# Five 16-row transfers added to ScalarE's DMA queue at the start of a fused attention and feed-forward kernel

## The chip, the cores and the metric

The kernel runs on 8 cores of one Trainium2 chip, one program per core, with no exchange between the cores. The metric is the device time in microseconds of the slowest core. Before the change it is 78.93 us, the median of 3 runs (78.5 to 79.28).

## The reference

The input is `x`, 4 sequences of 1024 tokens by 256. The reference is one pre-norm block of two layers, all in float32:

```
x = x + GLA(layernorm(x))                 # 4 heads, keys 64 wide, values 128 wide
x = x + (gelu(n @ U1 @ V1 + b1) @ U2) @ V2 + b2      # n = layernorm(x), ranks 64, 1024 hidden
GLA: q, k, v, g = x@Wq, x@Wk, x@Wv, x@Wg;  gate = log_sigmoid(x@w1@w2 + b) / 16
     o_t = sum over s <= t of (q_t . decay(s..t) k_s) v_s   (decay from the running sum of gate)
     out = (o / rms(o) * norm_w * silu(g)) @ Wo
```

## The kernel before

Each core owns 512 tokens, half a sequence, as four tiles of 128 tokens (`x_own`). It also reads the other 512 tokens of the first half in reversed order (`x_pre`, zeros for the cores that own a first half). From these it computes the recurrent state at its own border itself. Matmuls of the first part are done in split precision: each operand is a high and a low part, and three products are summed.

All streams are written out by hand, one block for each engine, and ordered by semaphores.

SyncE's block issues all the large loads in one fixed order on its queue: the four `x_pre` tiles in four transfers of 128 KB (`load_tokens(PRE, x_pre)`), `wk` (256 KB), `x_own` in two transfers of 256 KB, `wq` (256 KB), `wv` and `wg` (512 KB each), `wo`, and the feed-forward weights. Then it waits for the results and stores them.

ScalarE's block first preloads its table, then issues one load of its own queue: `pack[:, :]`, the small weights (161.5 KB). Its next instruction waits for that load, and makes the high parts of the two gate weights (L392, L393) and two small vectors (L394, L395). Then it waits for `wk`, makes `wk_hi` (L389), and only then takes the transposed prefix tokens out of PSUM (`take_xT(PRE)`, L331).

VectorE's block begins with `norm_moments(PRE, ...)` (L474, L477), which waits for each `x_pre` transfer. GpSimd makes the reciprocal roots (L272, L274). VectorE normalises (L489). TensorE, after 20 warm-up products of zeros (L930), transposes the normalised tokens (L706), and multiplies with `wk_hi` (L739). VectorE's later work in this stretch, in its order: low parts of the transposed prefix (L497) between the moments of the own tokens (L474 on `x_own`), then the shift of the own normalisation. The own tokens are normalised by ScalarE (L336), transposed, and the low-rank gate of the prefix is taken out (L340, L502). L727, `gate_z(PRE)`, is the first product that needs all of this. From there on the streams hold all data that they need next, up to the last store.

A DMA transfer adds 16 to its semaphore when it is complete. Every load here has a semaphore of its own.

Of the kernel before, what the change touches and what calls it, by code (L numbers as in the profile page):

```python
# [27 lines left out]
P = 128  # L28
# [29 lines left out]
def build(nc, x_own, x_pre, small, wq_d, wk_d, wv_d, wg_d, wo_d, u1_d, v1_d, b1_d, u2_d, v2_d, b2_d, out):  # L58
    with ExitStack() as ctx:
        def sb(name, *shape, dtype=F32):  # L60
            return ctx.enter_context(nc.sbuf_tensor(name, list(shape), dtype))
# [5 lines left out]
        def sem(name):  # L67
            return ctx.enter_context(nc.semaphore(name))
# [21 lines left out]
        split = {n: parts(n, *t.shape) for n, t in raw.items() if n != "wo"}  # L90
        out_bias = sb("out_bias", P, D)
        ident, causal, zeros = sb("ident", P, P), sb("causal", P, P), sb("zeros", P, P)
        neg_half, eps, eps_sum = sb("neg_half", P, HEADS), sb("eps", P, 2), sb("eps_sum", P, HEADS)


# [59 lines left out]
            for n in ("stats_done", "mv_done", "var_done", "rstd_done", "xn_done", "xT_ps", "xT_hi", "xT_lo"))  # L155
        low_ps, low_hi, low_done = ([sem(f"{n}_{g}") for g in BOTH] for n in ("low_ps", "low_hi", "low_done"))
        z_ps, soft_done = ([sem(f"{n}_{g}") for g in BOTH] for n in ("z_ps", "soft_done"))
        neg_done, norm_scaled = sem("neg_done"), sem("norm_scaled")
        after_zero, after_done, e_after_done = sem("after_zero"), sem("after_done"), sem("e_after_done")
        cum_done, eb_done, enb_done, fade_done = map(sem, ("cum_done", "eb_done", "enb_done", "fade_done"))  # L160
# [53 lines left out]
        @block.sync  # L214
        def _(sp):
            def load_tokens(g, src):
                n = NT // len(x_in[g])
                for h, arrived in enumerate(x_in[g]):
                    js = slice(h * n, (h + 1) * n)
                    sp.dma_start(x[g][:, js, :], src[:, js, :]).then_inc(arrived, 16)  # L220

            def load(name, dst, src):
                sp.dma_start(dst, src).then_inc(in_of[name], 16)

            load_tokens(PRE, x_pre)
            load("wk", raw["wk"][:, :, :], wk_d)
            load_tokens(OWN, x_own)
            load("wq", raw["wq"][:, :, :], wq_d)
            load("wv", raw["wv"][:, :, :], wv_d)
            load("wg", raw["wg"][:, :, :], wg_d)  # L230
            load("wo", raw["wo"][:, :, :], wo_d)
            load("v1", v1[:, :, :], v1_d)
            load("u1", u1[:, :, :], u1_d)
            load("b1", b1[RF:, :, :], b1_d)
            load("u2", u2[:, :, :], u2_d)
            load("v2", v2[:, :], v2_d)
            load("b2", out_bias[:, :], b2_d.to_broadcast([P, D]))
            for j in range(NT):
                sp.wait_ge(res_done, j + 1)
                sp.dma_start(out[:, j, :], res[:, j, :]).then_inc(stored, 16)  # L240
            sp.wait_ge(stored, 16 * NT)

        @block.gpsimd
# [78 lines left out]
        def _(act):  # L322
            act.preload_act_table_set("softplus")
            act.dma_start(pack[:, :], small).then_inc(in_of["small"], 16)

            def take_xT(g):

                for i in range(len(XT_BANKS[g])):
                    act.wait_ge(xT_ps[g], i + 1)
                    normed, t = normed_T(g, i)  # L330
                    act.activation(xT_p[g][0][:, :, t], normed, ACT.Copy).then_inc(xT_hi[g], 1)  # L331
# [740 lines left out]
```

## Time and profile before

| what | us |
|---|---|
| median of 3 runs (lowest, highest) | 78.93 (78.5, 79.28) |
| the profiled execution, its own time | 79.08 |
| its span on the slowest core, first to last instruction | 77.3 |
| PE busy in the span | 69.7 |
| DVE busy | 48.2 |
| ACT busy | 42.3 |
| POOL busy | 28.3 |

The span is that of core 3, the slowest of the 8 (75.1 to 77.3). The difference between 79.08 and 77.3, some 1.8 us, lies around the span. The page shows PE busy in all stretches but the first quarter's, where 20 warm-up products are counted as busy too. The DMA engines are busy in the first 21 us and at the end.

### The profile page before, as it was taken

What the parts mean: (1) busy time and instruction counts of PE and PEld (TensorE: products, weight loads), DVE (VectorE), ACT (ScalarE), POOL (GpSimd) and SP (SyncE); (2) the same over time, 40 slices, a digit from 0 to 9 for tenths busy, and PEclk for the clock granted to TensorE, in tenths of its full rate; (3) what the DMA queues carried; (4) which work ended last, traced back from release to release, by engine and by line L of the source; (5) the groups of instructions that cost most, each with busy time, mean ns of one, the idle gap of its engine ahead of it and who ended that gap; (6) DMA issues with size and microseconds to landing.
All of it is one profiled execution on the core that took longest, in us unless ns stands there. A gap on an engine that the chain in (4) does not pass through costs nothing.

```text
span 77.3 us, 1352 instructions; the slowest of 8 cores (75.1 to 77.3 us)
## 1 busy us (share of the span) xinstructions
PE 69.7 (90%) x480; PEld 58.4 (75%) x480; DVE 48.2 (62%) x121; ACT 42.3 (55%) x99; POOL 28.3 (37%) x52
## 2 busy tenths in 40 slices
PE   4999457977999999999999999999999999999940
PEld 4999334736788888798899898788997987677620
DVE  0060669418979999998170889397996894140460
ACT  5040053599738997899860005998429347548000
POOL 5604158766074039920000000887025306920000
PEclk9999999999999999999999999999999999999999
DMA  0856999999700000000000000000000000000043
GB/s 3 232 141 155 269 307 282 335 354 193 176 11 0 8 0 4 4 4 0 0 8 0 0 0 0 0 0 0 8 0 0 0 0 0 0 8 0 0 144 128
DMA packets 3111, 5.37 MB, mean 69 GB/s; under 512 B 352, under 2 KB 1888, under 8 KB 3104
## 3 DMA queue, kind: packets, MB, share of 16 engines
q1 hardware_dynamic: 2960, 5.11, 23.6%
q10 hardware_dynamic: 144, 0.17, 0.7%
q8 instruction: 4, 0.07, 0.3%
q14 instruction: 3, 0.02, 0.1%
HBM read 4.75 MB, written 0.52 MB: 68 GB/s over the span
## 4 chain that ended last, share of the span: by engine, by line
PE 73%; DVE 6%; ACT 2%; POOL 1%; issue 1%; POOLq 0%
PE bank L739 8%; PE bank L696 5%; PE bank L832 5%; PE bank L917 5%; PE bank L698 5%; PE bank L697 5%; PE bank L872 4%; PE bank L790 4%; PE bank L907 3%; PE bank L842 3%; PE bank L808 3%; PE bank L887 3%; PE bank L925 3%; PE bank L859 2%; PE bank L908 2%; PE bank L850 2%
## 5 line engine op out<-in xcount | busy, mean ns | idle before, releaser
L930 PE MATMUL bank<-zeros 128*128 128x128 f32 x42 | 7.8, 369 | 1.1 <-POOL zeros L246 1.1
L930 PEld LDWEIGHTS bank<-zeros 128*128 128x128 f32 x42 | 7.6, 282 | 1.1 <-POOL zeros L246 1.1
L363 ACT ACTIVATE sq<-bank 128x128 f32<-128x128 f32 x16 | 4.2, 292 | 7.5 <-PE bank L842 7.4
L307 POOL TENSOR_TENSOR meansq<-ssq,eps_sum 128x4 f32<-128x4 f32 x4 | 0.8, 202 | 15.5 <-ACT sq L363 15.5
L474 DVE BATCH_NORM_STATS2 stats_pre<-x_pre 128x6 f32<-128x256 f32 x4 | 1.7, 419 | 7.1 <-DMA x_pre<-x_pre_dram 7.1
L619 DVE SCALAR_TENSOR_TENSOR gate<-bank,rrms,gate 128x128 f32<-128x128 f32 x16 | 4.5, 345 | 1.9 <-POOL rrms L309 1.3
L597 DVE COPY_PREDICATED probs<-causal,bank 128x512 f32<-128x512 uint32 x4 | 2.7, 734 | 4.5 <-PE bank L832 2.5
L907 PE MATMUL bank<-lowT_own,v_hi 128*128 128x256 f32 x16 | 4.2, 298 | 0.0
L309 POOL TENSOR_TENSOR rrms<-meansq,neg_half 128x4 f32<-128x4 f32 x4 | 4.0, 1008 | 0.3
L872 PE MATMUL bank<-wo,wg 128*128 128x256 f32 x16 | 4.1, 380 | 0.0
L832 PE MATMUL bank<-vals,probs 128*128 128x128 f32 x32 | 4.1, 281 | 0.0
L832 PEld LDWEIGHTS bank<-vals,probs 128*128 128x128 f32 x32 | 3.7, 191 | 0.3 <-issue 0.3
L297 POOL TENSOR_TENSOR xn_pre_lo<-xn_pre,xn_pre_hi 128x1024 fp32r<-128x1024 f32 x1 | 2.4, 2422 | 4.2 <-DVE cum L516 4.2
L908 PE MATMUL bank<-lowT_pre,v_lo 128*128 128x256 f32 x16 | 3.9, 282 | 0.0
L313 POOL TENSOR_TENSOR var<-mv,eps 128x1 f32<-128x1 f32 x4 | 0.9, 224 | 7.5 <-DVE mv L633 7.5
L363 ACT ACTIVATION_READ_ACCUMULATOR sq<-bank 128x1 f32 x16 | 3.6, 223 | 0.0
L907 PEld LDWEIGHTS bank<-lowT_own,v_hi 128*128 128x128 f32 x16 | 3.0, 189 | 0.7 <-DVE lowT_own L644 0.7
L696 PE MATMUL bank<-wg_hi,xT_own_hi 128*128 128x512 f32 x8 | 3.4, 429 | 0.0
L265 POOL TENSOR_TENSOR wv_lo<-wv,wv_hi 128x1024 fp32r<-128x1024 f32 x1 | 2.4, 2400 | 2.8 <-DVE after L507 2.8
L346 ACT ACTIVATE soft<-bank,neg_bias 128x512 f32<-128x512 f32 x4 | 2.5, 684 | 1.4 <-PE bank L727 1.4
L648 DVE COPY qT<-bank 128x256 f32<-128x256 f32 x2 | 0.8, 425 | 4.0 <-PE bank L917 4.0
L336 ACT ACTIVATE xn_own<-x_own,shift,rstd_own 128x256 f32<-128x256 f32 x4 | 2.2, 594 | 2.0 <-DVE shift L483 1.9
(177 smaller groups left out, 208.5 us busy)
## 6 DMA issues: line engine op xcount, KB each, us to landing
x_pre<-x_pre_dram SPq DMA_DIRECT2D x4, 128.0 KB, 3.6
x_own<-x_own_dram SPq DMA_DIRECT2D x2, 256.0 KB, 7.3
wv<-wv_dram SPq DMA_DIRECT2D x1, 512.0 KB, 8.8
wg<-wg_dram SPq DMA_DIRECT2D x1, 512.0 KB, 10.6
wo<-wo_dram SPq DMA_DIRECT2D x1, 512.0 KB, 10.3
v<-v_dram SPq DMA_DIRECT2D x1, 512.0 KB, 12.4
out<-x_pre SPq DMA_DIRECT2D x4, 128.0 KB, 1.9
wk<-wk_dram SPq DMA_DIRECT2D x1, 256.0 KB, 6.8
```

Of the source, the lines that this page charges most:

```text
L309: pool.tensor_tensor(rrms[:, j, :], meansq[:, j, :], neg_half[:, :], ALU.pow).then_inc(rrms_done, 1)
L363: s = act.activation(sq[:, hh, e], banks[SCORE_BANK[pair][hh]][:, e], ACT.Square, accum_out=ssq[:, j, 2 * m + hh:2 * m + hh + 1])
L619: yj = dve.scalar_tensor_tensor(out=y[:, j, e], in0=banks[SCORE_BANK[pair][hh]][:, i * dv:(i + 1) * dv], scalar=rrms[:, j, 2 * m + hh:2 * ...
L696: mm(dst, left[0], right[0], start=first, stop=False)
L697: mm(dst, left[0], right[1], start=False, stop=False)
L698: return mm(dst, left[1], right[0], start=False, stop=last)
L739: s = mm(banks[bank[m]][:, :], split[name][w][:, k, m * P:(m + 1) * P], xT_p[g][t][:, k, :], start=(w == t == k == 0), stop=(w == 1 and k ...
L832: s = mm(banks[SCORE_BANK[pair][hh]][:, i * dv:(i + 1) * dv], probs[:, hh, i, :], vals[:, j, h * dv:(h + 1) * dv], start=(i == 0), stop=Fa ...
L872: s = mm(banks[PROJ_BANK[j]][:, 0:D], yT[j][:, h * P:(h + 1) * P], raw["wo"][:, h, :], start=(h == 0), stop=(h == HEADS - 1))
L907: mm(h, split["v1"][0][:, 2 * b + i, :], pT[:, t], start=True, stop=False)
L908: s = mm(h, split["v1"][1][:, 2 * b + i, :], pT_one[:, t], start=False, stop=True)
L930: mm(banks[WARM_BANK][:, 0:P], zeros[:, :], zeros[:, :], start=True, stop=True)
```

## The change

ScalarE issues five more transfers right behind that of the small weights. Each reads 16 rows (every eighth partition row) of 2 float32 values, 8 bytes a row, from the start of the row of one tensor in memory, in the order `wk`, `x_own`, `wq`, `wv`, `wg`. They land in a new tile `scratch` that nothing reads. The five share one new semaphore, `touched`, and SyncE waits for it just ahead of its last wait, so that no transfer is open when the program ends.

```diff
+        scratch = sb("scratch", 16, 5, 2)
...
+        touched = sem("touched")
...
                 sp.dma_start(out[:, j, :], res[:, j, :]).then_inc(stored, 16)
+            sp.wait_ge(touched, 16 * 5)
             sp.wait_ge(stored, 16 * NT)
...
             act.dma_start(pack[:, :], small).then_inc(in_of["small"], 16)
+            for i, source in enumerate((wk_d, x_own, wq_d, wv_d, wg_d)):
+                act.dma_start(scratch[:, i, :], source[0:P:P // 16, 0, 0:2]).then_inc(touched, 16)
```

## Rows read from the trace of the kernel before

**Rows 1.** Span and mean granted TensorE clock of five of the eight cores.

```profile
core 1: 76.6 us, clock 1.000
core 2: 75.1 us, clock 1.000
core 3: 77.3 us, clock 1.000
...
core 6: 76.4 us, clock 0.994
core 7: 77.0 us, clock 1.000
```

**Rows 2.** Timeline of core 3, start and duration in us, idle before in brackets.

```profile
1.06 7.46 PE L930 MATMUL bank<-zeros 128*128 128x128 f32 x40 [1.06 <-POOL zeros L246]
...
8.50 0.43 DVE L474 BATCH_NORM_STATS2 stats_pre<-x_pre 128x6 f32<-128x256 f32 x1 [2.60 <-DMA x_pre<-x_pre_dram]
...
9.50 0.63 ACT L389 ACTIVATE wk_hi<-wk 128x512 fp32r<-128x512 f32 x1 [4.14 <-DMA wk<-wk_dram]
...
10.57 0.73 DVE L489 TENSOR_SCALAR xn_pre<-x_pre,mv_pre,rstd_pre 128x256 f32<-128x256 f32 x2 [0.60 <-POOL rstd_pre L274]
...
12.57 1.18 PE L739 MATMUL bank<-xT_pre_hi,wk_hi 128*128 128x512 f32 x4 [0.55 <-ACT xT_pre_hi L331]
...
17.95 0.69 PE L727 MATMUL bank<-lowT_pre,w_split 128*128 128x512 f32 x2 [0.86 <-DVE lowT_pre L502]
```

**Rows 3.** Timeline of core 7.

```profile
8.20 0.43 DVE L474 BATCH_NORM_STATS2 stats_pre<-x_pre 128x6 f32<-128x256 f32 x1 [1.86 <-DMA x_pre<-x_pre_dram]
...
17.65 0.70 PE L727 MATMUL bank<-lowT_pre,w_split 128*128 128x512 f32 x2 [0.86 <-DVE lowT_pre L502]
```

**Rows 4.** Timeline of core 6.

```profile
6.17 0.43 DVE L474 BATCH_NORM_STATS2 stats_pre<-x_pre 128x6 f32<-128x256 f32 x1 [0.33 <-DMA x_pre<-x_pre_dram]
...
8.58 1.04 PE L706 MATMUL bank<-ident,xn_pre 128*128 128x128 f32 x8
...
16.59 0.70 PE L727 MATMUL bank<-lowT_pre,w_split 128*128 128x512 f32 x2 [0.86 <-DVE lowT_pre L502]
```

**Rows 5.** Timeline of core 1.

```profile
8.48 1.36 PE L706 MATMUL bank<-ident,xn_pre 128*128 128x128 f32 x8
...
9.14 0.63 ACT L389 ACTIVATE wk_hi<-wk 128x512 fp32r<-128x512 f32 x1 [3.60 <-DMA wk<-wk_dram]
...
17.03 0.71 PE L727 MATMUL bank<-lowT_pre,w_split 128*128 128x512 f32 x2 [0.86 <-DVE lowT_pre L502]
```

**Rows 6.** Core 3 by windows: busy us by engine, clock, DMA share, GB/s.

```profile
3.00:4.00 1.00, 1.00 (x7) 1.00 (x7) 0.00 (x0) 0.00 (x0) 0.17 (x1) 1.00 1.04 334
4.00:5.00 1.00, 1.00 (x6) 1.00 (x6) 0.48 (x2) 0.55 (x2) 0.00 (x0) 1.00 0.52 131
5.00:6.00 1.00, 1.00 (x7) 1.00 (x6) 0.91 (x4) 0.36 (x3) 0.19 (x1) 1.00 0.54 131
...
10.00:11.00 1.00, 0.26 (x3) 0.02 (x1) 0.43 (x2) 0.73 (x2) 0.53 (x1) 1.00 1.13 334
```

**Rows 7.** Timeline of core 3: DMA issues, and ScalarE's first activation.

```profile
0.81 1.79 SPq L220 DMA_DIRECT2D x_pre<-x_pre_dram  x4
0.83 0.39 ACTq L324 DMA_DIRECT2D pack<-small_dram  x1
...
4.45 0.42 ACT L392 ACTIVATE w_split<-pack 128x256 fp32r<-128x256 f32 x1 [2.37 <-DMA pack<-small_dram]
...
5.01 1.56 SPq L223 DMA_DIRECT2D wg<-wg_dram  x1
```

**Rows 8.** Core 3, ScalarE's DMA queue: packets, MB, share of 16 engines' span.

```profile
q10 hardware_dynamic: 144, 0.17, 0.7%
```

**Rows 9.** Core 3, the tile x_pre: shortest, median, longest time to landing.

```profile
DMA to landing us min/median/max: 1.8/2.7/6.3
```

## The prediction

> **What bounds the kernel now.** I read the spans of the eight cores first, since the metric is the slowest of them. They lie between 75.1 and 77.3 us at one clock [rows 1], so cores that do the same work differ by 2.2 us. The timelines say where. The first product with the low-rank gate, L727, starts at 17.95 on core 3, 17.65 on core 7, 16.59 on core 6 and 17.03 on core 1 [rows 2 to 5]. Span less this start is 77.3 - 17.95 = 59.35, 77.0 - 17.65 = 59.35, 76.4 - 16.59 = 59.8 and 76.6 - 17.03 = 59.6. The remaining four cores repeat this. So everything behind L727 takes 59.3 to 59.8 us whatever the loads did, and what decides between the cores has happened by 18 us. A change to loads can only act there.
>
> Ahead of L727 there are two regimes. On core 3 VectorE sat idle for 2.60 us until the fourth `x_pre` transfer had landed, at 8.50; L727 came 17.95 - 8.50 = 9.45 later [rows 2]. Core 7 has 17.65 - 8.20 = 9.45 again [rows 3]. Two other cores give the same 9.45 (with a rounding of 0.01). In this regime the last `x_pre` tile sets the end, us for us, through moments, root, normalisation, transposes, the own tokens' moments behind them on VectorE, and the gate. On core 6 the tile was there by 6.17, yet the transposes started only at 8.58, because TensorE's 20 warm-up products run to about then; L727 came 16.59 - 8.58 = 8.01 later [rows 4]. That is the floor: with loads as early as one likes, L727 is at about 16.6. Core 1 had its transposes at 8.48 and still reached L727 only 8.55 later, since `wk` landed at 9.14 there and ScalarE takes the transposed tokens behind `wk_hi` [rows 5].
>
> The windows of core 3 show what makes the fourth tile late. The DMA engines move 334 GB/s between 3 and 4 us, then 131 and 131 GB/s with a busy share of 0.52 and 0.54 between 4 and 6 us, and 334 again at 10 us [rows 6]. The transfers had been issued by 2.6 us [rows 7], and one of the four took 6.3 us to land where another took 1.8 [rows 9]. So the engines stood idle with work queued. The trace does not say on what; a first contact with each new tensor in memory would be one way to read it, and it is the one that the five added transfers would act on.
>
> **The change, part by part.** It removes nothing and moves nothing.
>
> *Issue on ScalarE.* The existing issue takes 0.39 us on its queue and ends at 1.22; the next activation waits for the small weights until 4.45 [rows 7]. Five more at 0.39 end at 1.22 + 5 x 0.39 = 3.2. Queued behind them are L392 to L395 and `wk_hi`. They are hidden by the wait for the small weights with 1.2 us to spare. The other end: the longest issue in the rows, 1.56 us when a queue is full [rows 7], five times 7.8, would end at 9.0 and delay `wk_hi`, at 9.50 on core 3 [rows 2], by about (the two splits and two vectors are some 0.9 us) 0.4 us. Little is queued so early; I take 3.2 and a cost of nothing. SyncE's four issues of `x_pre` took 1.79 us, 0.45 each, although ScalarE's issue ran beside the first of them [rows 7], so I see no slowing of one by the other and charge none. That could be wrong by as much as the five issues together, 2.0 us on SyncE's fourth issue at the very worst, but then the first pair would have shown part of it.
>
> *The packets.* Each transfer has 16 rows, one packet of 8 bytes on each of up to 16 engines, and a completion. That is 5 x 2 = 10 small packets an engine. The same queue's 144 packets, nearly all large ones, took 0.7% of 16 x 77.3 us = 8.7 us, 0.060 us each [rows 8]. So the upper bound is 10 x 0.060 = 0.6 us an engine, the lower one nothing, where they fall into gaps of engines that are half idle [rows 6]. A packet of 8 bytes is far from these of over a KB, and nearest to nothing; I take 0.
>
> One row speaks of where they fall. Ten packets behind the small weights are handled between about 3.2 and 4.5 us, beside the third and fourth `x_pre` transfers and not behind them: the small weights, issued beside the first `x_pre` tile, were in use at 4.45 [rows 7], four us ahead of the fourth tile [rows 2]. The Trainium skill ("DMA: Bandwidth & Descriptors", Queues, rings and completion order) says that an engine goes round its queues packet by packet; by that rule the added transfers take turns ahead of the last `x_pre` packets, which is the wrong side for this change. It gives the 0.6 us above at most as long as no packet stalls, and rival two below if one does.
>
> *What they may save.* If their first contact takes the stall out of `x_pre`'s way, the fourth tile lands on core 3 as it does on core 6, 6.2 instead of 8.5. The gain is not 2.3 us, for the warm-up is late next: L727 goes from 17.95 to 16.6, and the slowest core is then one like core 6, with 16.6 + 59.8 = 76.4. The gain is 77.3 - 76.4 = 0.9 us. On a core like core 1 an earlier `wk` gives 8.48 + 8.01 = 16.5, and 76.1. The loads of `x_own`, `wq`, `wv` and `wg` aren't waited for in any of these timelines, so what is saved there is worth nothing.
>
> *The wait at the end.* `touched` is complete dozens of us before SyncE reaches it: 0.
>
> **How it could go.**
>
> *No effect (the forecast).* The idle share at 4 to 6 us is not first contact of these tensors but the answer time of memory when 8 cores begin together, or comes from within `x_pre` itself. For it: the stall holds up packets of `x_pre`, a tensor already in use for 2 us [rows 2, 9], and that is no first contact. Also, the loads queued behind `wk` are first contacts too, and meet no such hole: at 10 us, past `wk`'s landing, 334 GB/s pass [rows 6]. Against: 0.52 of busy share is odd for plain load. The sum on the profiled run is 79.08 + 0 = 79.1; that run was 0.15 above the median, so 78.9. With the packets' bound it goes to 79.5. The Trainium skill (same page, Latency and other measured facts) puts the access to memory at 0.2 us on average and 2 us at high load; by that rule tiny early reads change nothing and the time is that of before. The trace shows a landing between 1.8 and 6.3 us for equal transfers [rows 9], more than the rule's spread.
>
> *Rival one: the touches take the stall (faster).* Worked out above: 79.1 - 0.9 = 78.2, on the median's footing 78.0; with `wk` on core 1 earlier too, and a slowest core of 76.1, 77.7. For it: the hole of 4 to 6 us begins about when the first `wk` packets are due, right behind 0.5 MB of `x_pre`, and afterwards the rate returns. Against: the touches run at most a us ahead of that moment, and the gain needs the four `x_pre` transfers to pass unhindered meanwhile.
>
> *Rival two: the stall moves ahead (slower).* If first contact does cost, and an engine that waits for such a packet holds up the packets behind it, five contacts stand in front of the third and fourth `x_pre` tiles at 3.2 us instead of one at 4.5. Place: the landing of the fourth tile. Price: DVE's wait there is 0.33 us on core 6 and 2.60 on core 3 [rows 4, 2]; a further hold of 1.0 us, between these ends, gives core 3 a landing at 9.5, L727 at 18.95, a span of 78.3 and 78.93 + 1.0 = 79.9. The full 2.6 gives 81.5. Point from which it decides: core 3 follows from the first 0.1 us; a core like core 6 only when its tile comes later than 16.59 - 9.45 = 7.1, a delay of 1.0. For it: packets of `x_pre`, which had passed well before, did wait. Against: ScalarE's and SyncE's queues are separate, and the requests may overlap.
>
> **How the numbers follow.** About 1% is what a measurement of this kernel can tell from no change, 78.1 to 79.7. No effect: 0.40, its own range 78.5 to 79.5. Rival one: 0.31, 77.7 to 78.3. Rival two: 0.29, 79.5 to 81.5, mostly below 80.3. The likeliest is 78.9. The range takes in rival one's 77.8 and rival two's middle: 77.8 to 80.1 leaves out under 2 in 10. Most of rival one (0.27) is beyond 1%, as 78.0 is 1.2% below; of rival two 0.25 is. The rest, 0.48, is within 1%.
>
> **What would show it.** In the profile after: span less the start of L727 stays 59.3 to 59.8 on each core. If not, my split of the kernel is wrong. ScalarE's five issues end before 4 us, and L392 still waits for the small weights; if L392 starts later than 4.9, the issues cost. With no effect the windows still show a hole below 150 GB/s between 4 and 7 us and the fourth `x_pre` landing at about 8 on the slowest cores. With rival one it lands at about 6 on all of them, transposes start with the end of the warm-up everywhere, and the spans draw together at 75.5 to 76.4. With rival two the hole begins at about 3.3 us, and L727 less the fourth landing is 9.45 on all eight. The prediction would be wrong above all by a hold of the fourth tile longer than 1 us, or if the warm-up's end isn't the floor.

## The result: 0.6% slower, and the profile after

| what | before | after |
|---|---|---|
| median of 20 runs each (lowest, highest), us | 79.07 (78.45, 80.35) | 79.85 (78.89, 80.95) |
| ratio of the times, 95% interval | | 1.0063 [1.0034, 1.0093] |
| the profiled execution, and its span, us | 79.08, 77.3 | 80.25, 78.5 |
| PE busy in the span, us | 69.7 | 70.7 |

0.63% of 79.07 is 0.50 us, while the medians in the table differ by 0.78: executions in which cores of one die ran long at a lower clock are in the medians but not in the ratio (8 of the 20 of after), and the profiled execution of after is one of them, so it is read core by core. The ratio lies within the forecast's 1% and the time within its range, but the interval leaves out "no effect at all". The difference is small.

Spans of after, in us, with the granted TensorE clock (cf. [rows 1]):

```profile
core 1: 77.1 us, clock 1.000
core 2: 77.1 us, clock 1.000
core 3: 78.5 us, clock 0.957
core 4: 76.0 us, clock 1.000
...
core 6: 76.5 us, clock 1.000
```

Timeline of core 3 of after (start, duration; cf. [rows 2, 7]; line numbers are up by 3 to 5):

```profile
0.83 0.39 ACTq L327 DMA_DIRECT2D pack<-small_dram  x1
1.25 0.45 ACTq L329 DMA_DIRECT2D scratch<-wk_dram  x1
...
3.14 0.44 ACTq L329 DMA_DIRECT2D scratch<-wg_dram  x1
...
4.50 0.42 ACT L397 ACTIVATE w_split<-pack 128x256 fp32r<-128x256 f32 x1 [2.41 <-DMA pack<-small_dram]
...
8.75 0.43 DVE L479 BATCH_NORM_STATS2 stats_pre<-x_pre 128x6 f32<-128x256 f32 x1 [2.67 <-DMA x_pre<-x_pre_dram]
...
9.38 0.63 ACT L394 ACTIVATE wk_hi<-wk 128x512 fp32r<-128x512 f32 x1 [3.97 <-DMA wk<-wk_dram]
...
13.18 2.05 PE L744 MATMUL bank<-xT_pre_hi,wk_hi 128*128 128x512 f32 x4 [0.35 <-ACT xT_pre_hi L336]
...
18.96 0.71 PE L732 MATMUL bank<-lowT_pre,w_split 128*128 128x512 f32 x2
```

The first product with the gate is L732 here (L727 before). It starts 18.96 - 8.75 = 10.2 us after the fourth `x_pre` tile, not 9.45. Four products of L744 (L739 before) took 2.05 us where [rows 2] has 1.18 for the same four. The windows say why (columns as in [rows 6]; the clock stands behind the last bracket):

```profile
7.00:8.00 1.00, 0.28 (x3) 0.09 (x1) 0.00 (x0) 0.00 (x0) 0.00 (x0) 1.00 0.88 208
8.00:9.00 1.00, 0.00 (x0) 0.00 (x0) 0.25 (x1) 0.00 (x0) 0.00 (x0) 1.00 1.09 305
9.00:10.00 1.00, 0.16 (x2) 0.20 (x2) 1.00 (x6) 0.61 (x1) 0.45 (x2) 1.00 0.91 301
...
11.00:12.00 1.00, 0.72 (x4) 0.69 (x5) 1.00 (x3) 0.14 (x1) 0.32 (x1) 0.51 1.05 334
```

TensorE ended its warm-up at 7.3 us, had no tile to transpose until 9.84, and from 11 us the granted clock was 0.51, the 1.2 GHz level; it stayed there until about 17.5 us. So a late fourth tile cost this core twice: the wait, and then some of the clock. Core 0 has its fourth tile at 8.20 and L732 at 17.66, the 9.45 of the prediction again.

On the cores at full clock, from the same view:

```profile
9.36 0.63 ACT L394 ACTIVATE wk_hi<-wk 128x512 fp32r<-128x512 f32 x1 [4.20 <-DMA wk<-wk_dram]
...
17.26 0.71 PE L732 MATMUL bank<-lowT_pre,w_split 128*128 128x512 f32 x2 [0.86 <-DVE lowT_pre L507]
```

That is core 1: 77.1 - 17.26 = 59.8, where before had 59.6. Core 2 gives 77.1 - 17.05 = 60.05, core 4 76.0 - 15.80 = 60.2 and core 6 76.5 - 16.78 = 59.7. Over all eight cores the mean of span less this start is 59.46 before and 59.75 after. Something behind L727 has become slower by 0.3 us, on the far side of the place where loads can act.

The two lines show a second thing. On core 1 the fourth tile was in use at 6.98, and L732 came 10.28 later; but it came 7.90 behind `wk_hi`. In before, core 1 has the same 7.9 [rows 5]. Over all 160 cores in the twenty profiles of this document, the first product with the gate starts within 0.04 us of the latest of three times on 145: the fourth tile's first use plus 9.45 (63 cores), the start of `wk_hi` plus 7.90 (59), and the first transposed tile plus 8.02 (23). So `wk` sets the end about as often as the fourth tile does.

The packets of ScalarE's queue, core 3 (cf. [rows 8]), and the median us from issue to landing of what it issued:

```profile
q10 hardware_dynamic: 304, 0.17, 0.7%
```

```profile
pack<-small_dram ACTq DMA_DIRECT2D x1, 161.5 KB, 3.6
scratch<-wk_dram ACTq DMA_DIRECT2D x1, 0.1 KB, 3.0
...
scratch<-wg_dram ACTq DMA_DIRECT2D x1, 0.1 KB, 6.3
```

304 packets instead of 144, the 160 or ten an engine that the prediction counted, and still 0.7% of the engines' span. But 128 bytes took 3.0 to 6.3 us to land; the last landed at 3.1 + 6.3 = 9.4.

### The profile page after: what moved, and what is told of

Read it like the earlier page. It is cut to its first block, busy times and chain, and to the rows that moved or that the text cites. A ratio compares the mean times of both kernels' runs of the same rounds, so it can differ in the third digit from the quotient of the medians.

```text
span 78.5 us, 1358 instructions; the slowest of 8 cores (76.0 to 78.5 us)
## 1 busy us (share of the span) xinstructions
PE 70.7 (90%) x480; PEld 59.4 (76%) x480; DVE 48.8 (62%) x121; ACT 42.6 (54%) x99; POOL 28.2 (36%) x52
## 4 chain that ended last, share of the span: by engine, by line
PE 81%; DVE 1%; ACT 1%; issue 0%
PE bank L744 13%; PE bank L701 5%; PE bank L837 5%; PE bank L922 5%; PE bank L702 5%; PE bank L703 5%; PE bank L877 4%; PE bank L795 4%; PE bank L723 3%; PE bank L912 3%; PE bank L847 3%; PE bank L711 3%; PE bank L813 3%; PE bank L892 3%; PE bank L930 2%; PE bank L864 2%
## 5 line engine op out<-in xcount | busy, mean ns | idle before, releaser
L935 PE MATMUL bank<-zeros 128*128 128x128 f32 x42 | 6.8, 333 | 1.1 <-POOL zeros L249 1.1
L935 PEld LDWEIGHTS bank<-zeros 128*128 128x128 f32 x42 | 6.6, 247 | 1.1 <-POOL zeros L249 1.1
L711 PE MATMUL bank<-ident,xn_pre 128*128 128x128 f32 x8 | 1.8, 361 | 3.3 <-DVE xn_pre L494 3.3
L711 PEld LDWEIGHTS bank<-ident,xn_pre 128*128 128x128 f32 x8 | 1.1, 173 | 3.8 <-issue 2.7
```

Of the source, the lines that this page charges most:

```text
L711: t = nc.tensor.transpose(banks[XT_BANKS[g][j // n]][:, at:at + P], xn[g][:, j, k * P:(k + 1) * P], ident[:, :])
L935: mm(banks[WARM_BANK][:, 0:P], zeros[:, :], zeros[:, :], start=True, stop=True)
```

## The experiments

**The measure.** The slowest of eight cores is a noisy figure, and the terms looked for are 0.05 to 0.3 us. So beside the time and its ratio I take the mean of the eight cores' spans in each execution, averaged over a kernel's executions ("mean span"). It scatters by 0.21 us from one execution to the next, so that 12 executions give it to ± 0.06 and 6 to ± 0.09. The kernel before has 76.15 ± 0.02 over 143 executions in five sets, which lie between 76.12 and 76.17 (two more, of 85.8 and 86.3 us, are left out). The 20 executions of after in the first comparison have 76.91; of those of before beside them only the times are on record, and not the cores.

**Change and no change, once more.** The changed kernel unaltered, `after_again`:

> The changed kernel once more, as the standard for the three others beside it. The first comparison gave 1.0063 [1.0034, 1.0093] against the kernel before. Theory A (the added transfers push the fourth x_pre tile and wk back by some tenths of a us, on average over the cores) expects 1.003 to 1.009 again, and over the 8 cores a mean start of the fourth x_pre moments 0.2 to 0.5 us later than the 7.07 of before, and a mean start of wk_hi some 0.5 us later than before. The rival, that the difference was chance of the draws of an unstable start, expects 0.998 to 1.003.

1.0034 [1.0001, 1.0068], 79.03 us, mean span 76.50 ± 0.06. Slower again, by 0.35 us. That is 0.4 us less than the same kernel's 76.91, far more than ± 0.06, and what differed between the two sets is not known. The later fourth tile and `wk_hi` that theory A expected did not show: they start at 7.13 and 8.45 in the mean over the cores, against 7.06 and 8.42 in the profile of before. And the kernel before, unaltered, against itself, `before_again`:

> The kernel before under its own label, for a profile of the same chip as the three beside it. Expected: ratio 1.000 within its interval; products of 512 columns in the stretch behind L727 that follow each other every 227 ns, as in the first profile of before, and an end of the span 0.34 us behind the last store's landing. If the chip were the cause, both would show the changed kernel's 231 ns and 0.40 us.

1.0055 [1.0012, 1.0098], though the medians are 78.75 and 78.70, and mean span 76.09 ± 0.06. So a ratio of 12 runs can be off by half a per cent in this kernel. From here on the mean span carries the argument and a ratio alone decides nothing.

**Which tensors, when, how many.** `touch_same`:

```diff
-            for i, source in enumerate((wk_d, x_own, wq_d, wv_d, wg_d)):
-                act.dma_start(scratch[:, i, :], source[0:P:P // 16, 0, 0:2]).then_inc(touched, 16)
+            for i in range(5):
+                act.dma_start(scratch[:, i, :], x_pre[0:P:P // 16, 0, 2 * i:2 * i + 2]).then_inc(touched, 16)
```

> The five added transfers all read x_pre, the tensor that is being loaded at that time, at five different columns, instead of wk, x_own, wq, wv and wg. Number, size and place on the queue are as in the changed kernel. Theory P (the packets themselves cost, whatever they read) expects the same as the changed kernel, 1.003 to 1.009 against before. Theory C (first contact with five tensors is what costs, ahead of x_pre's last packets) expects 0.999 to 1.002, and added transfers that land within 2.5 us of their issue, against 3 to 6.5 in the changed kernel.

0.9990 [0.9947, 1.0033], mean span 76.35 ± 0.06. The ratio is what theory C expected, but the landings are not: they took 3.8 us in the mean over the cores, not under 2.5, and as long as the 4.0 of `after_again`, which reads five tensors. `touch_late`, the same two lines of the change moved behind `take_xT(PRE)` in ScalarE's block:

> The same five transfers, issued by ScalarE only behind the two copies of the transposed prefix tokens (at about 10 to 12 us), where x_pre and wk have long landed. Nothing is left that could push them back. Both theories in which the early place is what costs expect 0.999 to 1.002 against before. A theory in which the issues on ScalarE or the wait at the end cost expects 1.003 or more: five issues of 0.44 us are 2.2 us of ScalarE's queue, at a place where L336 (the own tokens' normalisation, at 14.3 on core 3 of before) follows, with about 2 us to spare.

1.0045 [1.0009, 1.0081], 76.41 ± 0.06. `touch_twice`, with `scratch` 16 x 10 x 2, `(wk_d, ...) * 2`, and the wait on `16 * 10`:

> Ten added transfers: the same five, and then the same five again. Theory P (packets cost) expects about twice the loss, 1.008 to 1.015. Theory C (first contact costs) expects the loss of the changed kernel, 1.003 to 1.009, since the second five meet nothing new; ten issues of 0.45 us end at 1.2 + 4.7 = 5.9 and so may delay ScalarE's two splits to 5.9, still ahead of wk_hi at 7 to 9.5.

1.0061 [1.0022, 1.0099], 76.63 ± 0.06, by its ratio not the doubled loss of theory P. ScalarE's issues pushed the first split of the small weights (L392 in before) to 6.2 to 7.6 us there.

`touch_late` was the surprise. Its transfers start behind the first transposed tokens, when the fourth `x_pre` tile is long in use, and it still lost 0.26 us. What these kernels share is not the transfers' place but the new tile and the wait at the end.

**The wait alone.** `extra_wait` puts one more wait on a load that has long landed into the kernel before:

```diff
+            sp.wait_ge(in_of["b2"], 16)
             sp.wait_ge(stored, 16 * NT)
```

> The kernel before with one more wait of SyncE in front of its last one, on the semaphore of a load that ended 50 us earlier. If the wait itself is what moves the end of the span from 0.34 to 0.40 us behind the last store's landing, it does so here, +0.06 us on every core. If the added semaphore or the transfers do, the 0.34 stays.

1.0067 [1.0026, 1.0108], 76.18 ± 0.06. The end of the trace is sharper than the span. From the last store's landing to the start of the core's last instruction it is 0.34 us on all eight cores of before and 0.34 or 0.35 in `before_again` and `pad64`. In `extra_wait` it is 0.40 or 0.41, and 0.40 on all eight of after and `scratch_end`. The added wait costs 0.06 us, although in every profile it was complete long before. The trace also shows why it isn't hidden. The kernel writes it ahead of the wait for the stores, but SyncE's records have them the other way round: on core 3 of after the wait on `stored` stands 0.02 us behind the last landing and the one on `touched` 0.08 us behind it, and `extra_wait` has the same order. So it is paid behind the last store. A wait that the program really passes before that was not measured.

**The tile alone.** Tiles lie one behind another in each partition, in the order in which the kernel allocates them. `scratch` takes 64 bytes in each partition, so that `x_own`, `xT_own_hi` and all other tiles behind it move by 64 bytes; `wk_hi` and the other weights, ahead of it, stay. `pad64` is the kernel before with an unused tile at that place, and nothing else:

```diff
+        spare = sb("spare", 16, 5, 2)
```

> The kernel before with an unused tile of the size of scratch at scratch's place, and nothing else: no transfers, no wait. Theory L expects 231 ns for the products of 512 columns and a mean over the cores 0.2 us above before. Theory P expects no change, 227 ns and 0.00.

1.0067 [1.0019, 1.0115], 76.42 ± 0.06: a tile that nothing touches costs 0.27 us. Its place in the time is the spacing of the wide products. Timeline of core 1 of before, the first and the sixteenth of a series of 512-column products with `wv_hi`, then of core 2 of `pad64`:

```profile
25.33 0.39 PE L696 MATMUL bank<-wv_hi,xT_own_hi 128*128 128x512 f32 x1
...
28.73 0.39 PE L696 MATMUL bank<-wv_hi,xT_own_hi 128*128 128x512 f32 x1
```

```profile
25.50 0.39 PE L697 MATMUL bank<-wv_hi,xT_own_hi 128*128 128x512 f32 x1
...
29.00 0.40 PE L697 MATMUL bank<-wv_hi,xT_own_hi 128*128 128x512 f32 x1
```

3.40 / 15 = 0.227 us each against 3.50 / 15 = 0.233. The change has it too. Core 1 of after:

```profile
25.66 0.39 PE L701 MATMUL bank<-wv_hi,xT_own_hi 128*128 128x512 f32 x1
...
29.16 0.40 PE L701 MATMUL bank<-wv_hi,xT_own_hi 128*128 128x512 f32 x1
```

The granted clock was 1.000 on all three cores, and the kernel's instructions are the same. The median spacing over all eight cores is 227 ns in before and 231 in after. Behind L727 there are 73 places where one 512-column product directly follows another. Their spacings add up to 16.71 us in before (mean of the cores), 16.93 in after and 16.93 in `pad64`: 0.22 us more.

Is it that the tiles moved at all, or where they came to lie? The same tile 128 bytes and 512 bytes long, `pad128` and `pad512`:

```diff
-        spare = sb("spare", 16, 5, 2)
+        spare = sb("spare", 16, 16, 2)      # pad128;  16, 64, 2 in pad512
```

> The kernel before with an unused tile of 128 bytes a partition at scratch's place. The layout costs by where the tiles stand, not by the move as such: if the places in steps of 64 bytes alternate, 128 gives back the 227 ns and the time of before; if any move from the present places costs, 231 ns or more and 0.2 us in the mean over the cores, as with 64.

> The kernel before with an unused tile of 512 bytes a partition at scratch's place. 64 and 128 bytes gave 231 and 232 ns for the products of 512 columns, against 227. If the places repeat every 512 bytes, this gives 227 ns and 0.00 in the mean over the cores; if the distance to the weight tiles, which didn't move, is what counts, it gives 231 to 232 ns and 0.2 us.

`pad128`: 1.0081 [1.0044, 1.0119], 76.44 ± 0.06, spacing 231 to 232 ns, sum 16.96. `pad512`: 1.0029 [0.9986, 1.0072], 76.15 ± 0.06, sum 16.73, and its core 0 (timeline, the same pair of products) has the old spacing:

```profile
24.44 0.39 PE L697 MATMUL bank<-wv_hi,xT_own_hi 128*128 128x512 f32 x1
...
27.84 0.39 PE L697 MATMUL bank<-wv_hi,xT_own_hi 128*128 128x512 f32 x1
```

27.84 - 24.44 = 3.40 again. A shift by 64, 96 (`touch_twice`, 232 to 233 ns, sum 17.03) or 128 bytes costs, one by 512 does not. The twenty profiles leave no overlap: the sum is 16.91 to 17.05 us on every core of the seven kernels with tiles moved by 64 to 128 bytes, and 16.68 to 16.79 on every core of the other thirteen, whose medians are 227 to 229 ns. Which of the moved operands is read more slowly was not taken apart.

**The change with the tile out of the way.** `scratch_end` allocates `scratch` last, at 222240, where it moves nothing; `scratch_end2` is a repeat:

```diff
-        scratch = sb("scratch", 16, 5, 2)       # ahead of the tokens' tiles
...
+        scratch = sb("scratch", 16, 5, 2)       # last
```

> The changed kernel with all five transfers and the wait, but the tile scratch allocated behind all other tiles, so that no other tile's address moves (in the changed kernel scratch takes 64 bytes a partition ahead of the token tiles, and every tile behind it moves by 64). Theory L (layout: the move slows the products of 512 columns from 227 to 231 ns, 0.18 us over the 60 behind L727) expects 227 ns here and a mean over the cores some 0.2 us below the changed kernel's. Theory P (packets ahead of x_pre cost) expects the whole loss to stay, 0.33 us of the mean over the cores.

> The changed kernel with scratch behind all other tiles, once more: the first set had only 6 executions, with a mean over the cores of 76.55 where before has 76.16. Theory F (first contacts ahead of x_pre's last tile and wk cost by themselves, besides the layout) expects 0.2 to 0.4 us above before in the mean over the cores. Theory L (layout and the wait are all of it) expects 0.06 above before.

1.0162 [1.0091, 1.0233] with 6 runs and 1.0026 [0.9978, 1.0074] with 12; together 76.48 ± 0.05. The spacing is back at 227 to 228 ns, and 0.33 us are still lost. Beside 0.06 for the wait, some 0.27 belong to the transfers. But theory L had expected the mean span to fall by 0.2, and it stands where `after_again` has it, at 76.50. The three variants again on this footing: `touch_same_end` and a repeat, `touch_twice_end`, `touch_late_end`.

> The same with all five transfers reading x_pre. Theory F expects what the wait costs and no more, 0.06 us above before in the mean over the cores, and 0.2 to 0.3 below the kernel beside it that reads the five other tensors. A theory that small packets cost whatever they read expects the two to be equal.

> The five transfers from x_pre, scratch behind all other tiles, once more, since the first set had one execution of 87 us. Without it that set is 0.17 us above before in the mean over the cores (0.05 of it the wait), where the two sets that read the five other tensors are 0.33 above. If what is read makes no difference, this set comes nearer to 0.3; if first contact adds its own part, it stays at 0.1 to 0.2.

> Ten transfers (the five, twice), scratch behind all other tiles. Theory F expects the mean over the cores of the kernel with five (the second five meet nothing new), plus at most 0.1 for ScalarE's later start at 6 to 7.5 us. If packets cost, the excess over before doubles to 0.5 or more.

> The five transfers issued behind the copies of the transposed prefix tokens, scratch behind all other tiles: neither layout nor early place. Expected by every theory so far: 0.06 us (the wait) above before in the mean over the cores, and 0.2 to 0.3 below the early place if Theory F holds.

Ratios 0.9988 [0.9938, 1.0038], 1.0027 [0.9987, 1.0066], 1.0021 [0.9984, 1.0059] and 1.0000 [0.9964, 1.0036]; mean spans 76.32, 76.33, 76.41 and 76.22, each ± 0.06, the second kernel being a repeat of the first (one execution of 87.33 us is left out of the first). Late transfers cost nothing beyond the wait. Early ones cost a little. Against their twins with the moved tiles, the kernels with late and with ten transfers are 0.19 and 0.23 us shorter, and the one that reads `x_pre` only 0.03, as the changed kernel itself 0.02. The mean span, good to 0.06, does not show the tile in every pair; the products and the stretch behind L727, below, do.

How long the transfers took to land speaks against first contact. The five reads of `x_pre` alone took 3.9 and 4.1 us in the mean (`touch_same_end` and its repeat), those of five tensors 4.1 and 3.8 (`scratch_end`, `scratch_end2`). The late ones took 6.0, and the one of them that reads `wk` 5.0 to 5.9, though `wk` had landed whole before it was issued. Core 3 of `touch_same_end` and then of `touch_late_end`, KB and median us from issue to landing:

```profile
scratch<-x_pre_dram ACTq DMA_DIRECT2D x5, 0.1 KB, 3.0
```

```profile
scratch<-wk_dram ACTq DMA_DIRECT2D x1, 0.1 KB, 5.6
```

All terms together, by least squares over the mean spans of before and 15 sets of kernels that are it with or without tile, wait and transfers (the first comparison is left out, and the errors are widened to the scatter of the residuals):

```
kernel before                                76.16 +- 0.02
tiles moved by 64, 96 or 128 bytes           +0.19 +- 0.04
wait at the end                              +0.05 +- 0.05   (0.06 in the trace)
five early transfers from x_pre alone        +0.06 +- 0.06
five early transfers from five tensors       +0.21 +- 0.07
ten early transfers from five tensors        +0.22 +- 0.07
```

For the change that is 0.19 + 0.05 + 0.21 = 0.45 us, where `after_again` showed 0.35, the first comparison's ratio 0.50 and its mean span 0.75. With those 20 executions taken in, the tile comes to 0.23 ± 0.05 and the five early transfers to 0.32 ± 0.09, and the fit is worse. Terms and traces agree on the tile (0.22 us in the products) and on the wait (0.06 at the end). A third figure agrees: span less the start of L727, in the mean over the cores, is 59.65 to 59.81 in the seven profiles with moved tiles and 59.46 to 59.62 in the other thirteen; eight of those thirteen and five of the seven have the longer end of 0.06 in it as well.

Five tensors against one is 0.15 us with an error of 0.07, and ten transfers cost no more than five. By themselves both lean towards first contact over mere packets; the equal landing times above lean the other way. What the early transfers cost is known only roughly, 0.2 to 0.3 us, and how they cost it stays open.

**Is the hole at 4 to 6 us first contact with `wk`?** `gap_before` holds `wk` back until `x_pre` is complete:

```diff
+            sp.wait_ge(x_in[PRE][3], 16)          # between load_tokens(PRE, x_pre) and the load of wk
```

> The kernel before, with SyncE waiting for the fourth x_pre tile before it issues wk and the rest. Nothing but x_pre and the small weights is then on the DMA engines until that tile has landed. If first contact with wk (queued behind it) is what holds x_pre's last packets, the fourth tile lands on all cores at 4.5 to 5.5 us and the hole at 4 to 6 us is gone from the x_pre part. If the hole belongs to the start itself (memory under eight cores' load), the fourth tile still comes at 6 to 8 us on some cores. wk then lands later than in the kernel before, so the time is expected to be 1 to 2 us longer either way.

1.0103 [1.0024, 1.0182], 6 runs, 76.90 ± 0.09. Core 0, windows, then its issue of `wk`:

```profile
3.00:4.00 1.00, 1.00 (x7) 1.00 (x6) 0.43 (x1) 0.20 (x1) 0.17 (x1) 1.00 0.91 284
4.00:5.00 1.00, 1.00 (x6) 1.00 (x6) 0.72 (x4) 0.71 (x4) 0.04 (x1) 1.00 0.54 77
5.00:6.00 1.00, 1.00 (x7) 1.00 (x6) 0.35 (x1) 0.00 (x0) 0.86 (x2) 1.00 0.41 87
6.00:7.00 1.00, 1.00 (x7) 1.00 (x7) 0.60 (x4) 0.00 (x0) 0.00 (x0) 1.00 0.00 0
```

```profile
6.39 0.33 SPq L223 DMA_DIRECT2D wk<-wk_dram  x1
6.40 0.43 DVE L475 BATCH_NORM_STATS2 stats_pre<-x_pre 128x6 f32<-128x256 f32 x1 [1.05 <-DMA x_pre<-x_pre_dram]
```

The hole is there, at 77 and 87 GB/s and a share of 0.54 and 0.41, and `wk` isn't issued until 6.39. Part of the low rate is that little is left to move: these last 164 KB are all that was left to load. But they took 2 us, where the microsecond before had passed 284 KB. So it is no contact with `wk`, `x_own` or the others. The fourth tile came at 6.13 in the mean, against 6.65 and 7.06 in the two profiles of before: what is queued behind it delays it by some 0.7 us, but the stall is its own. Holding `wk` back then cost more than that. `wk_hi` started at 8.95 in the mean instead of 8.4, and on three cores L727 came 0.8 to 1.5 us later than any of the three bounds has it, with VectorE waiting there for `x_own`.

**What the other queue does to the fourth tile.** `pack_behind` takes the small weights off ScalarE's queue and puts them behind `x_pre` on SyncE's, ahead of `wk`:

```diff
+            load("small", pack[:, :], small)                          # SyncE, between x_pre and wk
-            act.dma_start(pack[:, :], small).then_inc(in_of["small"], 16)
```

> The kernel before with the load of the small weights moved from ScalarE's queue to SyncE's, behind the four x_pre transfers and ahead of wk. It takes turns from x_pre no more; 161.5 KB less are ahead of the fourth tile, about 0.5 us at 334 GB/s. If turns taken from x_pre are what makes the fourth tile late, it lands 0.3 to 0.5 us earlier on the mean over the cores, and the mean over the cores falls by 0.1 to 0.4 us (the warm-up's end at 8.0 to 8.7 us limits it). If the hole at 4 to 6 us is independent of that, nothing changes.

1.0002 [0.9949, 1.0055], 78.74 us, 76.09 ± 0.06. Core 0, timeline:

```profile
4.91 0.76 DVE L474 BATCH_NORM_STATS2 stats_pre<-x_pre 128x6 f32<-128x256 f32 x2 [0.27 <-DMA x_pre<-x_pre_dram]
...
7.03 0.42 ACT L392 ACTIVATE w_split<-pack 128x256 fp32r<-128x256 f32 x1 [4.94 <-DMA pack<-small_dram]
...
8.55 0.63 ACT L389 ACTIVATE wk_hi<-wk 128x512 fp32r<-128x512 f32 x1 [0.62 <-DMA wk<-wk_dram]
...
16.45 0.70 PE L727 MATMUL bank<-lowT_pre,w_split 128*128 128x512 f32 x2 [0.86 <-DVE lowT_pre L502]
```

Here the last two `x_pre` tiles are in use from 4.91 on, where [rows 2] has the fourth at 8.50. Over the cores it comes at 5.89, about a microsecond earlier than in kernels that leave the small weights where they were (6.88). But L727 at 16.45 is again 7.90 behind `wk_hi`, and so it is on all eight cores. The gain goes back there: the small weights are in use at 7.56 instead of 4.3 in the mean, `wk_hi` moves to 9.20, on two cores to 10.9 and 11.1, and L727 is at 17.09 in the mean. The bound passed from one load to another.

Last, the other order, `touch_first_end`: `scratch` last, the five transfers ahead of the small weights on ScalarE's queue.

> The five transfers ahead of the small weights on ScalarE's queue, scratch behind all other tiles. The contacts come about 1 us earlier (issue from 0.83 to 3.2 us) and the small weights are issued 2.3 us later, with 4 us to spare. If first contacts of wk and the others are worth making early at all, it is here: a gain of 0.1 to 0.3 us in the mean over the cores. If they only take turns from x_pre, the loss of 0.2 to 0.3 stays, or shrinks as 0.165 MB of small weights move out of the way of the first x_pre tiles.

1.0293 [1.0222, 1.0364], 6 runs, 80.97 us, mean span 78.44 ± 0.09. Core 3, timeline:

```profile
3.13 0.44 ACTq L329 DMA_DIRECT2D pack<-small_dram  x1
...
7.36 0.86 DVE L479 BATCH_NORM_STATS2 stats_pre<-x_pre 128x6 f32<-128x256 f32 x2 [2.61 <-DMA x_pre<-x_pre_dram]
...
10.96 0.42 ACT L397 ACTIVATE w_split<-pack 128x256 fp32r<-128x256 f32 x1 [8.88 <-DMA pack<-small_dram]
...
19.66 0.70 PE L732 MATMUL bank<-lowT_pre,w_split 128*128 128x512 f32 x2 [0.64 <-DVE lowT_pre L507]
```

The small weights are issued 2.3 us later and come 6.1 us later (10.39 against 4.3 in the mean). `wk_hi`, queued behind their splits on ScalarE, follows (11.21 in the mean), and L732 is at 19.09 us in the mean, against 16.72 for L727 in the eight profiles of kernels without early transfers. All of the loss of 2.3 us lies in this delay: five transfers that cost some 0.2 us behind the small weights cost 3% ahead of them. The fourth `x_pre` tile is hardly earlier for it (6.73 in the mean, 6.88 in those eight). Why a load takes twice as long behind five tiny ones was not taken apart.

## Why the prediction was right, and where it failed

The time forecast, 78.9 and no measurable change, missed a loss of 0.4 to 0.5 us (0.35 in the repeat). The class (within 1%) and the range held.

**The step that failed is "It removes nothing and moves nothing".** With it the prediction charged nothing for the tile and nothing for the wait, and concluded that "everything behind L727 takes 59.3 to 59.8 us whatever the loads did", so that a change to loads could act only ahead of it. The change is not only loads. The tile moved every tile behind it by 64 bytes, and 512-column products went from 227 to 231 ns (in single series 233): 0.19 ± 0.04 us by the spans, 0.22 by the products. `pad64` shows it by the tile alone; the slower products are gone with `scratch_end` and `pad512`, and in `pad512` the longer span too. The stated test, span less start of L727 within 59.3 to 59.8, pointed to it with 60.05 and 60.2 on two of the four cores at full clock. Core by core it is a weak test, as unmoved kernels reach 59.95 and 60.1 on single cores as well; the mean over the eight cores, 59.46 against 59.75, is what carries it.

**The wait at the end, 0.** That it is long complete was right. That it is therefore free was not: 0.06 us on every core, since in the trace it stands behind the wait for the stores and not ahead of it, and the end of the program follows.

**Issues on ScalarE.** 5 x 0.39, ending at 3.2, were 5 x 0.45, ending at 3.14 + 0.44 = 3.58. L397 (L392 before) still waited for the small weights, at 4.50 on core 3 and 4.21 in the mean against 4.33 before. Hidden, as said. The margin was real and not wide: `touch_twice` used it up, by two us. Even that cost nothing more as far as the sets can tell (0.22 against 0.21 us): on six cores `wk_hi` came later still, and on the two where it followed right behind the splits, at 7.00 and 7.13, the transposes decided.

**Packets.** Taken as 0 with an upper bound of 0.6 us. The bound held; the early transfers cost 0.21 ± 0.07 from five tensors and 0.06 ± 0.06 from one, the first comparison not counted. The term was undersized, if those 0.21 are the packets' and not something else's that came with them.

**The hole.** The forecast read it as not first contact of the five tensors. `gap_before` shows this: the hole stands with nothing but `x_pre` and the small weights queued. Core 3 of after still has it, with 91 and 104 GB/s from 4 to 6 us, as the forecast said. What it is stays open. The rest of that forecast (answer time when eight cores begin together) was only argued, and no run here had fewer cores.

**Rival one (faster, 78.0)** is excluded with it. No kernel with early touches brought the fourth tile or the span forward by more than the scatter.

**Rival two (slower, by the landing of the fourth tile)** had the right sign and the wrong size: not 1.0 us but about 0.2. In its favour: the profiles of six kernels with early transfers from five tensors have the fourth tile at 7.25 and L727 at 16.93 in the mean, those of eight kernels without them or with late ones 6.88 and 16.72. The 0.37 us of the tile are clear of the scatter (0.11), the 0.21 of L727 are not (0.13). And `pack_behind` shows that what runs beside `x_pre` on the other queue costs it a microsecond. The Trainium skill ("DMA: Bandwidth & Descriptors", Queues, rings and completion order) says that an engine takes its queues in turn; by that rule packets on ScalarE's queue go between those of `x_pre`, and the trace of `pack_behind` agrees, with 5.89 against 6.88.

**9.45 us from fourth tile to L727** held on cores 0, 5, 6 and 7 of after. It did not hold on core 3, 10.2, where TensorE's clock had fallen to 0.51 after 2.5 us without work, nor on cores 1, 2 and 4, where `wk_hi` came last. The prediction saw that path on core 1 of before and put no price on it beyond rival one. The 8.01 behind the transposes held as a least distance in every profile. But "about 16.6" as the floor did not: the transposes can start well before 8.58. In before itself core 2 has them at 7.64 and L727 at 15.84, and the earliest in any profile is 15.38. So the most that rival one could gain was put too low; the forecast itself did not use the floor.

In 20 executions of after 38% of the cores had a mean clock under 0.985, and those cores took 77.37 us instead of 76.63. In before it is 21 to 27% by set, and in the repeat of the changed kernel 23%. At 0.74 us each, the extra cores of the first comparison are worth some 0.1 us of its larger loss (an estimate); no run shows that the change brings them about.

## What to carry to other kernels

Whatever a change allocates is part of the change: put a new tile last (in this kernel a shift by 512 bytes did no harm either), and compare the spacing of unchanged products before and after. Charge a wait near the end of the program as time, even when it is complete, and look in the trace for where it really stands. Before pricing a load, list everything that the first dependent product waits for: here three bounds took turns, and what one gained the next gave back. An early prod at memory is worth its trial only after an experiment has shown that first contact is what the stall is made of; here holding back the suspected loads showed at once that it was not.

## What the runs showed of the hardware

- The spacing of 512-column products depends on where in a partition the operands lie: a median of 227 to 229 ns on every core with the tiles in place or moved by 512 bytes, 231 to 233 with tiles moved by 64, 96 or 128 bytes, at the same clock.
- A transfer of 128 bytes took 3.0 to 6.3 us to land beside the first loads. The Trainium skill ("DMA: Bandwidth & Descriptors", Latency and other measured facts) puts an access to memory at 2 us under high load and the shortest round trip at about 0.8 us; the trace shows more than either in each of the five. Issued at 9 to 13 us, beside the large loads of the other queue, they took 5.0 to 7.6 us, the read of the landed `wk` among them 5.0 to 5.9. The 161.5 KB of small weights took 7.8 us to land behind five such transfers and 3.6 us ahead of them, on core 3.
- With eight cores loading at once the rate falls early on: every core of before has a microsecond between 4 and 7 us with only 67 to 135 GB/s, where up to 346 pass just before. It is so on core 0 of `gap_before` too (77 and 87 GB/s), where nothing is queued behind `x_pre`.
- A completed wait that stands behind the wait for the stores costs 0.06 us at the end.
- Two comparisons of one kernel with itself may differ by more than their intervals say: 1.0055 [1.0012, 1.0098] for `before_again`.
